# Graph network on one core: two PSUM banks and another order of the work in the first attention layer, one-hots of both sorts by scalar comparisons

### Which function is being tuned?

```python
def _L0_gnn_ref(h, edge_index, w, fc_w, fc_b, bias):      # 4 heads, 32 in, 32 out
    hp = jnp.einsum('nf,hfo->hno', h, w)
    a_src = jnp.einsum('hnf,f->hn', hp, fc_w[0, :f_out])
    a_dst = jnp.einsum('hnf,f->hn', hp, fc_w[0, f_out:])
    e = a_src[:, src] + a_dst[:, dst] + fc_b[0]
    e = jax.nn.leaky_relu(e, negative_slope=0.2)
    seg_max = jax.ops.segment_max(e.T, src, num_segments=n)
    e = jnp.exp(e - seg_max.T[:, src])
    att = e / jax.ops.segment_sum(e.T, src, num_segments=n).T[:, src]
    msg = att[:, :, None] * hp[:, dst, :]
    agg = jax.vmap(lambda m: jax.ops.segment_sum(m, src, num_segments=n))(msg)
    return agg.mean(axis=0) + bias
...
h = jnp.maximum(_layernorm(x, axis=-1), 0.0)
x = x + _L0_gnn_ref(h, edge_index, ...)
x = x + _L1_gnn_ref(relu(layernorm(x)), ...)   # attention, segments by dst
x = x + _L2_gnn_ref(relu(layernorm(x)), ...)   # three spline convolutions
x = x + _L3_gnn_ref(relu(layernorm(x)), ...)   # attention
```

### What was edited?

In the first layer alone, groups take turns at two banks for the sums (0 and 4), two for the statistics (1 and 5) and two buffers for the scores. TensorE's body becomes: spread the scales of g - 1 (`rescale`), take group g in, then transpose the carried results of g - 1. VectorE gets a body of its own, `plain_body`, in which the products and scores of g + 1 are made in the middle of body g, and the block maximum comes ahead of the carry's scan. The other attention layers keep their order; the former `outward` is only split in two there. In both sorts the low-digit one-hot (8 x 128 values per partition) is made by 8 scalar comparisons of the same row of numbers with one column each in float32, instead of one comparison of two broadcast tensors; the digits are first copied to float32. In sort 0 the same holds for the count of sort 1. The count of sort 0 ahead of it keeps the old form. Hunks that only pass the buffer's number on are cut.

```diff
--- before.py
+++ after.py
@@ -138,6 +138,9 @@
         keys_st = [sb(f"keys_st{u}", [EP, EB]) for u in range(2)]
         lo_st = [sb(f"lo_st{u}", [EP, EB], BF) for u in range(2)]
         hi_st = [sb(f"hi_st{u}", [EP, EB], BF) for u in range(2)]
+        lo_fs = [sb(f"lo_fs{u}", [EP, EB]) for u in range(2)]
+        lo_fc = [sb(f"lo_fc{u}", [EP, EB]) for u in range(2)]
+        s_lofs = sem("s_lofs"); s_lofc = sem("s_lofc")
         rank_in = sb("rank_in", [EP, EB])
         picked = carve2(EB * NT, FP, EP).rearrange("p (j c) -> p j c", c=NT)
         baseline = sb("baseline", [EP, EB])
...
@@ -226,6 +229,7 @@
+        sc2 = carve2(R * H).rearrange("p (r h) -> p r h", h=H)
...
@@ -694,17 +698,30 @@
 
 
 
-                v.tensor_tensor(ohlo[k][u], iota_b[0:EP, None, :].to_broadcast([EP, EB, P]),
-                                sort_lo[k][:, bass.ds(g * EB, EB)].unsqueeze(2).to_broadcast([EP, EB, P]),
-                                ALU.is_equal).then_inc(s_oh2, 1)
+                n = k * SORTS + g + 1
+                v.tensor_copy(lo_fs[u][:, :], sort_lo[k][:, bass.ds(g * EB, EB)]).then_inc(s_lofs, 1)
+                if k == 0:
+                    v.tensor_copy(lo_fc[u][:, :], lo_b[1][:, bass.ds(g * EB, EB)]).then_inc(s_lofc, 1)
                 v.tensor_tensor(ohhi[k][u], iota_b[0:EP, None, 0:NT].to_broadcast([EP, EB, NT]),
                                 sort_hi[k][:, bass.ds(g * EB, EB)].unsqueeze(2).to_broadcast([EP, EB, NT]),
                                 ALU.is_equal).then_inc(s_oh2, 1)
                 v.tensor_copy(lo_st[u][:, :], sort_lo[k][:, bass.ds(g * EB, EB)]).then_inc(s_oh2, 1)
                 v.tensor_scalar(hi_st[u][:, :], sort_hi[k][:, bass.ds(g * EB, EB)], 128.0, None, ALU.mult).then_inc(s_oh2, 1)
                 v.tensor_copy(keys_st[u][:, :], sort_f[k][:, bass.ds(g * EB, EB)]).then_inc(s_oh2, 1)
+                dve.wait_ge(s_lofs, n)
+                for j in range(EB):
+                    last = v.tensor_scalar(ohlo[k][u][:, j, :], iota_b[0:EP, :], lo_fs[u][:, j:j + 1], None, ALU.is_equal)
+                last.then_inc(s_oh2, 1)
                 if k == 0:
-                    count(g, u, 1)
+                    if not (isinstance(g, int) and g < 2):
+                        dve.wait_ge(s_hist, SORTS + g - 1)
+                    v.tensor_tensor(ohhi[1][u], iota_b[0:EP, None, 0:NT].to_broadcast([EP, EB, NT]),
+                                    hi_b[1][:, bass.ds(g * EB, EB)].unsqueeze(2).to_broadcast([EP, EB, NT]),
+                                    ALU.is_equal).then_inc(s_oh, 1)
+                    dve.wait_ge(s_lofc, g + 1)
+                    for j in range(EB):
+                        last = v.tensor_scalar(ohlo[1][u][:, j, :], iota_b[0:EP, :], lo_fc[u][:, j:j + 1], None, ALU.is_equal)
+                    last.then_inc(s_oh, 1)
...
@@ -920,6 +937,9 @@
             def attention(l):
                 a, f, q, pf = ATT[l], TABF[l], QF[l], PF[l]
                 dve.wait_ge(s_tabr, l + 1)
+                num_of = (bank[0], bank[4] if l == 0 else bank[0])
+                stat_of = (bank[1], bank[5] if l == 0 else bank[1])
+                sc_of = (sc_, sc2 if l == 0 else sc_)
...
-                        v.tensor_tensor(dif[:, :, :], X[:, :, F:F + H], qall[:, bass.ds(g, 1), :].to_broadcast([P, R, H]), ALU.add).then_inc(s_prod, 1)
+                        v.tensor_tensor(sc_of[u][:, :, :], X[:, :, F:F + H], qall[:, bass.ds(g, 1), :].to_broadcast([P, R, H]), ALU.add).then_inc(s_prod, 1)
...
-                        v.scalar_tensor_tensor(sc_[:, :, :], dif[:, :, :], 0.2, dif[:, :, :], ALU.mult, ALU.max).then_inc(s_raw, 1)
+                        v.scalar_tensor_tensor(sc_of[u][:, :, :], sc_of[u][:, :, :], 0.2, sc_of[u][:, :, :], ALU.mult, ALU.max).then_inc(s_raw, 1)
...
-                    v.tensor_reduce(stat[:, H:2 * H], sc_[:, :, :].rearrange("p r h -> p h r"), AX.X, ALU.max).then_inc(s_bmax, 1)
+                    v.tensor_reduce(stat[:, H:2 * H], sc_of[u][:, :, :].rearrange("p r h -> p h r"), AX.X, ALU.max).then_inc(s_bmax, 1)
...
+                    v.tensor_tensor_scan(runmax[:, 1:P + 1], penr[:, :], stat_of[u][0:H, P:2 * P], runmax[:, 0:1], ALU.add, ALU.max).then_inc(s_runmax, 1)
...
+                    v.tensor_tensor(num1[0:pf, :], num_of[u][0:pf, 0:P], wE[0:pf, 0:P], ALU.mult).then_inc(s_num1, 1)
...
+                def plain_body(g, u, b, o, last=False):
+                    carry_in(g - 1)
+                    block_max(g, u)
+                    carry_max(g - 1, 1 - u)
+                    less_max(g, u)
+                    carry_diff(g - 1, 1 - u)
+                    carry_clip(g - 1)
+                    if not last:
+                        products(g + 1, 1 - u, (b + 1) % RING, o + (b + 1) // RING)
+                        scores(g + 1, 1 - u)
+                    carry_same(g - 1)
+                    block_den(g)
+                    carry_den1(g - 1, 1 - u)
+                    weighted(g, u, b)
+                    carry_den(g - 1, 1 - u)
+                    carry_num1(g - 1, 1 - u)
+                    carry_num(g - 1, 1 - u)
...
+                if l == 0:
+                    products(1, 1, 1, 0)
+                    scores(1, 1)
+                    plain_body(1, 1, 1, 0)
+                    plain_body(2, 0, 2, 0)
+                    with dve.Fori(0, (G - 7) // RING) as i:
+                        for m in range(RING):
+                            plain_body(RING * i + 3 + m, (3 + m) % 2, (3 + m) % RING, i + (3 + m) // RING)
+                    for g in range(G - 4, G):
+                        plain_body(g, g % 2, g % RING, g // RING, g == G - 1)
+                else:
+                    quads(dve, body, 1)
...
+                num_of = (bank[0], bank[4] if l == 0 else bank[0])
+                stat_of = (bank[1], bank[5] if l == 0 else bank[1])
+
                 def inward(g, u):
                     n = a * G + g + 1
                     pe.wait_ge(s_den, n)
+                    if l:
+                        pe.wait_ge(s_part, n - G)
+                        tr(bank[0][0:pf, 0:P], part[:, 0:pf], ident[:, :])
+                    tr(stat_of[u][0:H, 0:P], stat[:, 0:H], ident[:, :])
+                    tr(stat_of[u][0:H, P:2 * P], stat[:, H:2 * H], ident[:, :]).then_inc(s_partT, 1)
                     if l == 0:
-                        tr(bank[1][0:H, 0:P], stat[:, 0:H], ident[:, :])
-                        tr(bank[1][0:H, P:2 * P], stat[:, H:2 * H], ident[:, :]).then_inc(s_partT, 1)
                         pe.wait_ge(s_wv, n)
                         for r in range(R):
-                            last = mm(bank[0][:, 0:P], wprod[u][:, r * P:(r + 1) * P], ident[:, :], start=(r == 0), stop=(r == R - 1))
+                            last = mm(num_of[u][:, 0:P], wprod[u][:, r * P:(r + 1) * P], ident[:, :], start=(r == 0), stop=(r == R - 1))
                         last.then_inc(s_sums, 1)
-                        return
...
-                def outward(g, u):
+
+                def rescale(g):
                     n = a * G + g + 1
                     pe.wait_ge(s_w0, n)
                     mm(bank[2][:, 0:2 * P], sel[:, 0 if pf == P else 1, :], ww[:, :, :].rearrange("p a b -> p (a b)"),
                        start=True, stop=True).then_inc(s_wx, 1)
+
+                def outward(g, u):
...
                 def body(g, u):
-                    outward(g - 1, 1 - u)
-                    inward(g, u)
+                    rescale(g - 1)
+                    if l:
+                        outward(g - 1, 1 - u)
+                        inward(g, u)
+                    else:
+                        inward(g, u)
+                        outward(g - 1, 1 - u)
...
                 body(G - 1, 0)
+                rescale(G - 1)
                 outward(G - 1, 0)
```

More of the change, by code:

```diff
@@ L964, in products, with scores @@
                                         Q.rearrange("p (h c) -> p h c", h=H).unsqueeze(1).to_broadcast([P, R, H, F]), ALU.mult).then_inc(s_prod, 1)
-                def scores(g):
+                def scores(g, u):
                     dve.wait_ge(s_prod, a * G + g + 1)
                     if l == 0:
-                        v.scalar_tensor_tensor(sc_[:, :, :], dif[:, :, :], 0.2, dif[:, :, :], ALU.mult, ALU.max).then_inc(s_raw, 1)
+                        v.scalar_tensor_tensor(sc_of[u][:, :, :], sc_of[u][:, :, :], 0.2, sc_of[u][:, :, :], ALU.mult, ALU.max).then_inc(s_raw, 1)
                     else:
@@ L980, in penalty, with block_max @@
                     v.tensor_tensor(sc_[:, :, :], sc_[:, :, :], slots(pen[:, bass.ds(g, 1), :]), ALU.add).then_inc(s_scored, 1)
-                def block_max(g):
+                def block_max(g, u):
                     n = a * G + g + 1
@@ L989, in block_max, with less_max @@
                         dve.wait_ge(s_partT, n - 1)
-                    v.tensor_reduce(stat[:, H:2 * H], sc_[:, :, :].rearrange("p r h -> p h r"), AX.X, ALU.max).then_inc(s_bmax, 1)
-                def less_max(g):
```

(66 more changed lines are left out.)

### What did one profiled run look like?

The page is one execution under the profiler, slowest core; times in us unless marked ns, Lnnn a source line. Parts: engine busy times, 40 slices in busy tenths (PEclk is TensorE's granted clock), DMA queues, the critical chain, the costliest instruction groups (busy, mean ns, idle before and its releaser), DMA issues.

```text
span 9310.1 us, 197754 instructions
## 1 busy us (share of the span) xinstructions
PE 5608.0 (60%) x65725; PEld 4674.7 (50%) x65725; DVE 5726.8 (62%) x18765; ACT 2418.5 (26%) x5374; POOL 6086.3 (65%) x6293
## 2 busy tenths in 40 slices
PE   3666656666657773333327888688868887333332
PEld 2555556665546662111116777577757776211111
DVE  8555554444446665555545666466646665688886
ACT  0222212222211111010004555355535554111110
POOL 2777767777731114777776777577757777577775
PEclk9555555555555555555557888788878888555555
DMA  1100010000011111111111111111111111111111
GB/s 60 40 2 2 2 25 16 16 16 16 16 42 32 32 30 45 30 30 30 30 27 22 24 24 24 20 24 24 24 20 24 24 24 30 26 26 26 26 27 27
DMA packets 484017, 234.22 MB, mean 25 GB/s; under 512 B 277194, under 2 KB 464180, under 8 KB 480979
## 3 DMA queue, kind: packets, MB, share of 16 engines
q0 software_dynamic: 200736, 110.14, 7.4%
q1 hardware_dynamic: 283224, 123.39, 5.4%
HBM read 162.38 MB, written 70.62 MB: 25 GB/s over the span
## 4 chain that ended last, share of the span: by engine, by line
POOL 57%; issue 24%; PE 8%; DVE 4%; DMA 4%; ACT 1%; POOLq 1%; DVEq 0%; SPq 0%; ACTq 0%
POOL rows L608 40%; POOL d_sorted L583 8%; POOL d_slots L583 8%; PE bank L1389 3%; DMA d_sorted<-row_st,pos_st 2%; POOL comb L618 1%; PE bank L1400 1%; DMA rows<-d_tab,idx_st 1%; DVE conv L660 1%; DMA d_slots<-pay_st,pos_st 1%; PE bank L1408 1%; POOL d_flags L575 0%; DMA rows<-d_sorted 0%; PE bank L1530 0%; PE bank L1532 0%
## 5 line engine op out<-in xcount | busy, mean ns | idle before, releaser
L608 POOL DMA_INDIRECT rows<-d_tab,idx_st x4182 | 3958.8, 947 | 1549.9 <-issue 1264.8
L1660 ACT ACTIVATE conv<-bank 128x512 f32<-128x512 f32 x1476 | 1373.0, 1084 | 958.6 <-PE bank L1468 904.9
L1491 PE MATMUL bank<-comb 128*128 128x160 bf16 x11160 | 1089.1, 270 | 221.0 <-DVE comb L1188 196.7
L583 POOL DMA_INDIRECT d_sorted<-row_st,pos_st x984 | 963.7, 979 | 334.9 <-issue 309.9
L1491 PEld LDWEIGHTS bank<-comb 128*128 128x128 bf16 x11160 | 1004.9, 116 | 268.2 <-DVE comb L1188 192.3
L1400 PE MATMUL bank<-ww,sel 4*128 4x256 f32 x738 | 439.3, 696 | 996.0 <-DVE ww L1057 996.0
L1194 DVE TENSOR_TENSOR conv<-rows,bank 128x1024 f32<-128x1024 f32 x369 | 450.7, 1221 | 944.6 <-DMA rows<-d_tab,idx_st 944.5
L583 POOL DMA_INDIRECT d_slots<-pay_st,pos_st x784 | 835.1, 1065 | 250.6 <-issue 247.3
L1468 PE MATMUL bank<-fill,conv 32*128 32x64 f32 x23616 | 764.1, 278 | 205.3 <-DVE conv L1194 142.2
L1326 PE MATMUL bank<-conv 128*128 128x25 f32 x3536 | 844.5, 361 | 0.0
L1468 PEld LDWEIGHTS bank<-fill,conv 32*128 32x128 f32 x23616 | 714.5, 190 | 234.1 <-issue 200.4
(11 more groups left out here) (291 smaller groups left out, 11457.4 us busy)
## 6 DMA issues: line engine op xcount, KB each, us to landing
rows<-d_tab,idx_st POOLq DMA_INDIRECT x4182
comb<-d_lo SPq DMA_DIRECT2D x372, 64.0 KB
d_sorted<-comb SPq DMA_DIRECT2D x16, 1107.0 KB
rows<-d_sorted SPq DMA_DIRECT2D x123, 144.0 KB, 2.1
d_blk<-conv SPq DMA_DIRECT2D x246, 66.0 KB
d_sorted<-row_st,pos_st POOLq DMA_INDIRECT x984, 2.1
d_slots<-pay_st,pos_st POOLq DMA_INDIRECT x784, 2.1
window<-d_q SPq DMA_DIRECT2D x123, 64.0 KB
```

The costliest lines, as they stand in the source:

```text
L583: pool.indirect_dma_start(out=D["sorted" if k else "slots0"], out_offset=bass.IndirectOffsetOnAxis(ap=pos_st[u][:, j:j + 1], axis=0), in_= ...
L608: pool.indirect_dma_start(out=rows[b][:, r * f:(r + 1) * f], out_offset=None, in_=D[f"tab{l}"], in_offset=bass.IndirectOffsetOnAxis(ap=idx ...
L1491: last = mm(spread_x[:, j, :, :], oh[:, k, j * P:(j + 1) * P], xparts[:, part, :, :].rearrange("p (a k) f -> p k a f", k=LO)[:, k, :, :], ...
L1660: last = cp(view[:, i, :, :, :], bank[4 + i][:, :].rearrange("p (j b k) -> p j b k", j=R, k=16), ACT.Copy)
```

### How fast was the old version?

| | us |
|---|---|
| time, median of 3 runs (lowest, highest) | 9328.62 (9320.34, 9331.25) |
| the profiled execution's own time | 9311.87 |
| its span | 9310.1 |
| busy: PE (TensorE matmul) | 5608.0 (60%) |
| busy: PEld (TensorE weight load) | 4674.7 (50%) |
| busy: DVE (VectorE) | 5726.8 (62%) |
| busy: ACT (ScalarE) | 2418.5 (26%) |
| busy: POOL (GpSimd) | 6086.3 (65%) |

### Faster or slower?

Change in run time: -3.6%.

The changed kernel takes 8986.53 us (median of 4 runs, 8985.51 to 8988.73) against 9324.48 us for the kernel before, which is 0.9637 of its time (95% interval 0.9621 to 0.9654), or 338 us less.

The account below looks back on a forecast made before the run. The prediction took TensorE's half-clock work to bound first-layer groups and GpSimd's scatters to pace the sorts. From 9329 us it took 148 for the first layer and 65 for the sorts, giving 9116 us, range 9030 to 9230.

Parts of the forecast that it names:

- TensorE idled 1.4 us per group behind a closed loop: First layer: TensorE waits for ScalarE's copy and VectorE's scans before going on, idling 1.36 to 1.5 us per group.
- the copy and the scans would be covered: First layer: the last group's transposes come behind the 8 summing matmuls, which cover ScalarE's copy and VectorE's scans.
- TensorE's own work at the half clock: First layer after the change: 4.53 us plus about 1 us for the spread, so 5.5 us per group.
- 148 forecast: First layer: a gain of 1.2 us per group over 123 groups, 148 us.
- VectorE lay below TensorE: First layer after the change: VectorE's 4.7 us per group and one wait lie below TensorE's 5.5 us.
- the sorts are paced by GpSimd: Both sorts: GpSimd goes from scatter to scatter with only its issue gap.
- two-tensor comparisons stretch its scatters: Sorts: a scatter starting inside one takes 1.57 us; stretch 84 us in sort 0, 21 in sort 1.
- 65 us: Sorts: gain taken from the 105 us of scatter stretch, as the high-digit comparisons remain.
- The feared case: Sorts: 8 or 16 short comparisons stop GpSimd longer, 330 us; first layer gains half; 9590 us; slower given 0.04.

### Why the gain was larger than predicted

The main cause of the outcome is TensorE's new order with two banks in the first layer. It opened the loop in which TensorE waited for VectorE's scans and VectorE for TensorE, and a group went from 6.77 to 4.76 us, 246 of the 338 us; the scalar comparisons in the sorts gave the other 92 us. With only TensorE's order and the banks changed, the kernel took 9111.8 us where the kernel before took 9300.2 on the same chip: 188 us. VectorE's new order on top of that gave another 58 us (9054.1 us), and with TensorE's old order it gave nothing (9300.1 us). The order and the banks were not tried apart.

**That TensorE idled 1.4 us per group behind a closed loop, and that the copy and the scans would be covered: right.** With TensorE's old order put back alone (and the sorts as before), its gap of 1.36 us at the result's transpose was there again, and so was the whole time. In the changed kernel the scans run beside the summing matmuls, and the copy already beside the two transposes of the statistics.

**That TensorE's own work at the half clock would set 5.5 us per group: wrong.** This is the step that failed, and it cost the forecast 98 us (148 forecast, 246 measured). The sum took the half clock of the kernel before as given. But that clock followed TensorE's pauses: it was 0.57 of full with the gap and 0.80 in the new order, and TensorE's busy time per group fell from 5.3 to 4.1 us. That the pauses are the cause was shown on the old order: four matmuls without use, put in the gap, raised the granted clock from 0.57 to 0.93 and made the kernel 106 us faster (9300.2 to 9194.1 us). The Trainium skill, page "TensorE: Matmul & The Clock Gate", section "HAM oscillation — how this bites in real kernels", tells of a loop in which TensorE's waits for DMAs throttle it again in each round. These traces agree in that a loop's pauses cost the clock, with 0.57 and 0.93, though the pauses here are waits of 1.4 us for VectorE, and the half clock held for several groups on end before the full one came back for a while.

The sum also had two small slips. The group that it was read from shows 4.53 us of TensorE's work from the result's transpose to the spread and 1.22 us for the spread, where the forecast took about 1, so 5.75 us at the half clock and not 5.5; and 6.78 us less 5.5 is 1.28 us per group and not 1.2. They pull against each other (6.78 less 5.75 us gives 127 us for 123 groups) and explain none of the miss.

**That VectorE lay below TensorE: wrong as well.** In the changed kernel VectorE is busy 96% of the first layer and waits for nothing, while TensorE waits for VectorE, and a group's length doesn't depend on the clock that TensorE had in it: 4.79 us in the mean of the groups that had the full clock throughout and 4.80 us of those that had the half (before: 7.17 us for groups at the half, 6.43 us for those with some full clock). With two useless TensorE matmuls more per group, some 0.5 us at the full clock, a group took 4.91 instead of 4.79 us and the kernel about 20 us more; part of that was saved by the clock, which rose from 0.80 to 0.86, and VectorE began to wait now and then (4.7 us in 350 us). So VectorE sets the pace, and TensorE would take over with little more work. How long a group would take if TensorE stayed at the half clock throughout was not tried: in the changed kernel the half clock never held for two whole groups, and what TensorE lost in one it could make good in the next. The 5.75 us above are an estimate for it, which would make TensorE the slower one again. What the new order gains by the better clock and what by the overlap can't be split either, as the overlap brings the clock.

**That the sorts are paced by GpSimd and that two-tensor comparisons stretch its scatters: right, but 65 us was too small.** The sorts gave 92 us (sort 0 75, sort 1 17), as the two traces say; the kernel with the sorts put back was 1.0% of the time slower, 93 us. The forecast took 65 of the 105 us of stretch as won and kept 40 for the high-digit comparisons, which stayed as they were. That was too much. In the changed kernel the stretch left in sort 0 is 6 us (the mean scatter is 970 ns at a median of 962, so 8 ns times 784). In the kernel before, an estimate by the ends of the scatters puts the high-digit comparisons' share at some 22 us. In sort 0, 84 scatters that started in the sort's own low-digit comparison ran long and ended 0.83 us behind its end, so the high-digit one that follows on it held none of them; of the 94 that started in the low-digit comparison of the count, 52 ended 0.83 us behind the high-digit one, 0.28 us later than the rest. The other scatters that high-digit comparisons held, some 45 in both sorts, lost less than 0.2 us each.

That the form with a scalar is what won, and not the shortness, was shown with the eight short comparisons written with two tensors: single scatters took up to 3.8 us and the sorts took 289 us more than with scalars (1205.8 and 1349.0 us against 1009.3 and 1256.7). There a scatter waited not only for the instruction in which it started but for every short one that followed on it.

**The feared case, short comparisons in a row that stop GpSimd longer: it did not come, since the scalar form hardly holds GpSimd (the median scatter that starts among them takes 0.96 us).** It comes with the two-tensor form, with 1224 ns per scatter in sort 0 and sorts 196 us longer than before the change, where 330 were feared. The Trainium skill, page "SBUF — State Buffer", section "Who interferes with whom", states that a VectorE instruction with two SBUF inputs contends with a GpSimd instruction that reads SBUF, as its second input comes through the shared read interface. These traces agree, with a scatter of 1.57 us before the change where one that meets no such instruction takes 0.96 us, and they add that short ones in a row hold as one.

### What carries over to other kernels?

When an engine is the slow one in a loop and also pauses in it, don't price its work after the change at the clock of before: take the pause away on paper, take its work at either clock from the rows, and ask which other engine is then the longest (here VectorE's 4.7 us of work per group, which the first layer's busy times of the kernel before already showed, was the answer within about 0.1 us). Two engines that waited for each other across iterations were freed here by a long piece of work between the question and the answer, with a second buffer for what the answer still reads; reordering the other engine alone gave nothing. Where GpSimd issues DMAs, keep VectorE's instructions with two SBUF tensors few and apart, and use the form with a scalar where one operand is a column.

### What did the runs show of the hardware?

- A run of short VectorE instructions with two SBUF inputs can hold GpSimd's indirect DMA as one block. Eight of 128 elements each, one of 200 and eight more let a scatter that starts in them finish only 0.84 us behind the last one: 3.00 us for one that takes 0.96 us free. With one of 1024 elements followed by one of 200, in the kernel before, this was so for 52 of 94 scatters in one place of sort 0 and for none of 84 in another; the traces don't show why.
- Eight scalar comparisons of a bfloat16 row with a float32 column take 1.39 us and the eight two-tensor ones 1.70 us for the same output; the scalar form costs GpSimd next to nothing (the median scatter that starts among them took 0.96 us).
- Work of no use can make a kernel faster: four more matmuls per group raised the granted clock of the stage from 0.57 to 0.93 and took 106 us off.
